# New instruction orders on five engines of a post-norm layer with linear attention and an expert block

## What was changed

A load moved and the lists written in another order.

The same calls are made with the same operands, but for the number of unread `keep_warm` products, 25 behind instead of 29. The load of `W1` goes from third place on ScalarE's queue to fifth on SyncE's, behind `x_tok[0]`. `fold_values` stands directly behind `fold_features`, and the lists of GpSimd, ScalarE, VectorE and TensorE have a new order. Nothing is changed in how slot scalars are made; only the calls of `slots` and `places` stand elsewhere.

```diff
@@ SyncE
             sp.dma_start(x_tok[0][:], d["x"][0].rearrange("(t p) d -> p t d", p=P)).then_inc(s_ld_x[0], 16)
+            sp.dma_start(wf1[:], d["W1"]).then_inc(s_ld_f1, 16)
             sp.dma_start(rw[:], d["rw"]).then_inc(s_ld_r, 16)
@@ GpSimd
             last_as_float(0)
-            low_part(0, 1)
-            index_row(1, 0)
-            places(0, 0)
-            places(0, 1)
-            places(0, 2)
-            index_row(1, 1)
-            index_row(1, 2)
             low_part(1, 1)
+            index_row(1, 1)
+            index_row(1, 2)
             last_as_float(1)
             places(1, 0)
             places(1, 1)
+            places(0, 0)
+            places(0, 1)
+            places(0, 2)
...
@@ ScalarE
-            act.dma_start(wf1[:], d["W1"]).then_inc(s_ld_f1, 16)
...
             feature_weights(0)
+            values(0, 0)
             exps(0, 0)
-            values(0, 0)
+            values(1, 0)
             exps(1, 0)
-            values(1, 0)
             features(0, 0)
-            features(1, 0)
             exps(0, 1)
             values(0, 1)
+            features(1, 0)
+            features(0, 1)
...
             router_silu(0, 0)
             router_in(0, 1)
+            ffn_in(1, 1)
+            high_part(0, 0)
+            router_silu(0, 1)
+            silu_in(0, 0)
+            silu_in(0, 1)
             relu(1, 1, 0)
             relu(1, 1, 1)
-            router_silu(0, 1)
-            silu_in(0, 0)
...
             row_sums(0)
-            slots(0, 0)
+            row_sums(1)
             chosen_exps(0)
+            high_part(1, 1)
             gathered(0, 0)
-            high_part(1, 1)
             gate_silu(0, 0)
+            chosen_exps(1)
             gathered(0, 1)
+            hidden(0, 0)
             gate_silu(0, 1)
-            hidden(0, 0)
-            row_sums(1)
-            chosen_exps(1)
-            hidden(0, 1)
             gathered(1, 0)
             gate_silu(0, 2)
+            slots(1, 0)
+            gate_silu(1, 0)
+            slots(0, 0)
             slots(0, 1)
-            gate_silu(1, 0)
             weighted(0, 0)
...
@@ VectorE
+            constants()
             feature_weights(1)
+            value_weights()
             maxima(0, 0)
-            value_weights()
...
             normalise(1, 1, 0)
+            top(0, 0)
+            where(0, 0)
+            take(0, 0)
             ffn_out(1, 1)
+            top(0, 1)
             sums(1, 1, 1)
-            top(0, 0)
-            take(0, 0)
+            take(0, 1)
             moments(1, 1, 1)
-            top(0, 1)
-            where(0, 0)
-            take(0, 1)
             where(0, 1)
             top(0, 2)
             take(0, 2)
             where(0, 2)
             top(0, 3)
             where(0, 3)
+            top(1, 0)
             last_index_row(0)
-            top(1, 0)
-            turn(0, 0)
-            one_hot(0, 0)
             where(1, 0)
             take(1, 0)
+            one_hot(0, 0)
+            top(1, 1)
             normalise(1, 1, 1)
-            top(1, 1)
-            one_hot(0, 1)
             take(1, 1)
             where(1, 1)
             top(1, 2)
-            gated(0, 0)
+            one_hot(0, 1)
             take(1, 2)
             where(1, 2)
             top(1, 3)
+            gated(0, 0)
+            where(1, 3)
             weights(0, 0)
-            where(1, 3)
...
@@ TensorE
             keep_warm(0, 3, 8)
             fold_features()
-            keep_warm(0, 3, 2)
+            fold_values()
+            keep_warm(0, 3, 1)
             project(0, 0)
-            fold_values()
+            project_values(0, 0)
             project(1, 0)
-            project_values(0, 0)
             project_values(1, 0)
             project(0, 1)
             transpose_features(0, 0)
-            centre_router()
-            transpose_features(1, 0)
+            project_values(0, 1)
             project(1, 1)
             scores(0, 0)
...
             gate_value(0, 1)
             transpose_hidden(0, 0)
+            spread(1)
             gate_value(0, 2)
-            spread(1)
+            gather(1, 0)
             expert_down(0, 0)
-            transpose_hidden(0, 1)
-            gather(1, 0)
-            gate_value(0, 3)
             gate_value(1, 0)
             gate_value(1, 1)
+            gate_value(0, 3)
+            transpose_hidden(0, 1)
+            transpose_hidden(1, 0)
             gather(1, 1)
...
```

More of the change, by code:

```diff
@@ L295, in _ @@
             inv_std(0, 0, 1)
+            inv_std(1, 0, 0)
             inv_std(0, 1, 1)
             residual(1)
-            inv_std(1, 0, 0)
             inv_std(1, 0, 1)
+            low_part(0, 0)
             inv_std(1, 1, 0)
+            index_row(0, 0)
             inv_std(1, 1, 1)
-            low_part(0, 0)
-            index_row(0, 0)
             low_part(1, 0)
@@ L306, in _ @@
             index_row(0, 2)
-            last_as_float(0)
             low_part(0, 1)
             index_row(1, 0)
+            last_as_float(0)
+            low_part(1, 1)
+            index_row(1, 1)
+            index_row(1, 2)
+            last_as_float(1)
+            places(1, 0)
+            places(1, 1)
             places(0, 0)
@@ L321, in _ @@
             places(1, 3)
+            inv_std(2, 0, 0)
             inv_std(2, 0, 1)
-            inv_std(2, 0, 0)
             inv_std(2, 1, 0)
@@ L462, in _ @@
             values(1, 1)
-            features(0, 1)
+            ffn_in(0, 0)
             features(1, 1)
-            ffn_in(0, 0)
-            ffn_in(1, 0)
             relu(0, 0, 0)
             relu(0, 0, 1)
+            ffn_in(1, 0)
+            ffn_in(0, 1)
             relu(1, 0, 0)
-            ffn_in(0, 1)
-            relu(1, 0, 1)
+            router_in(0, 0)
             relu(0, 1, 0)
             relu(0, 1, 1)
-            router_in(0, 0)
-            ffn_in(1, 1)
+            relu(1, 0, 1)
@@ L476, in _ @@
             router_silu(0, 0)
             router_in(0, 1)
+            ffn_in(1, 1)
[3 more added lines that the diff above has]
+            silu_in(0, 1)
             relu(1, 1, 0)
             relu(1, 1, 1)
-            router_silu(0, 1)
-            silu_in(0, 0)
+            high_part(1, 0)
+            high_part(0, 1)
             router_in(1, 0)
-            silu_in(0, 1)
-            high_part(1, 0)
             router_in(1, 1)
             router_silu(1, 0)
-            high_part(0, 0)
@@ L488, in _ @@
             router_silu(1, 1)
             silu_in(1, 0)
-            high_part(0, 1)
             silu_in(1, 1)
             row_sums(0)
-            slots(0, 0)
+            row_sums(1)
             chosen_exps(0)
+            high_part(1, 1)
             gathered(0, 0)
-            high_part(1, 1)
             gate_silu(0, 0)
+            chosen_exps(1)
             gathered(0, 1)
+            hidden(0, 0)
             gate_silu(0, 1)
-            hidden(0, 0)
-            row_sums(1)
-            chosen_exps(1)
@@ L503, in _ @@
-            hidden(0, 1)
             gathered(1, 0)
             gate_silu(0, 2)
+            slots(1, 0)
+            gate_silu(1, 0)
+            slots(0, 0)
             slots(0, 1)
-            gate_silu(1, 0)
             weighted(0, 0)
+            hidden(0, 1)
+            hidden(1, 0)
+            gate_silu(0, 3)
+            gathered(1, 1)
             gate_silu(1, 1)
-            gathered(1, 1)
-            gate_silu(0, 3)
+            weighted(0, 1)
             hidden(0, 2)
-            hidden(1, 0)
@@ L514, in _ @@
-            weighted(0, 1)
-            slots(1, 0)
             slots(1, 1)
+            gate_silu(1, 2)
+            weighted(0, 2)
             weighted(1, 0)
-            gate_silu(1, 2)
+            hidden(0, 3)
             hidden(1, 1)
-            hidden(0, 3)
-            weighted(0, 2)
             gate_silu(1, 3)
+            weighted(0, 3)
             weighted(1, 1)
             hidden(1, 2)
-            weighted(0, 3)
             weighted(1, 2)
@@ L687, in combined @@
                 dve.tensor_reduce(y3[b][:, t, :], sum_bank(b, t).rearrange("p (n d) -> p d n", n=2), AX.X, ALU.add).then_inc(s_y3[b], 1)
+            constants()
             feature_weights(1)
+            value_weights()
             maxima(0, 0)
-            value_weights()
             maxima(1, 0)
             maxima(0, 1)
+            mask_scores(0, 0)
             maxima(1, 1)
-            mask_scores(0, 0)
-            mask_scores(1, 0)
             denominators(0, 0)
@@ L700, in _ @@
             head_sum(0, 0, 1)
+            mask_scores(1, 0)
             sums(0, 0, 0)
+            moments(0, 0, 0)
+            mask_scores(0, 1)
+            normalise(0, 0, 0)
             denominators(1, 0)
-            moments(0, 0, 0)
             reciprocals(1, 0)
@@ L707, in _ @@
             sums(0, 1, 0)
[L708 to L712, removed]
             denominators(0, 1)
             reciprocals(0, 1)
+            moments(0, 1, 0)
             head_sum(0, 1, 0)
```

(111 more changed lines are left out.)

## The computation

```python
# attention: q, k -> positive features, causal running sums, then a feed-forward block
def _phi(x, omega):
    z = einsum('bhsd,md->bhsm', x, omega) - 0.5 * sum(x * x, -1, keepdims=True)
    z = z - max(z, -1, keepdims=True)
    return exp(z) / sqrt(m) + FEAT_EPS
S_kv, s_k = cumulative(kp * v), cumulative(kp)          # over tokens
attn = (qp @ S_kv / (qp @ s_k + FEAT_EPS)) @ Wo
h = gamma * (x + attn - mu) / sqrt(var + 1e6) + beta
x = _layernorm(x + relu(h @ W1 + b1) @ W2 + b2)
# experts: each of 16 experts picks its 32 best tokens of a sequence
logits = silu(x @ router_w1) @ router_w2
weights, idx = top_k(softmax(logits.T), 32); weights /= sum(weights) + 1e-9
out = (silu(x[idx] @ w1) * (x[idx] @ w2)) @ w3 * weights
x = _layernorm(x + scatter_add(idx, out))
```

## The kernel as it stood

| what | value |
|---|---|
| time, median of 3 runs | 65.35 us (65.33 to 65.52) |
| profiled execution, its time | 65.14 us |
| profiled execution, span of its slowest core | 63.3 us (cores 62.3 to 63.3) |
| TensorE busy | 55.8 us (88%) |
| ScalarE busy | 40.6 us (64%) |
| VectorE busy | 39.3 us (62%) |
| GpSimd busy | 24.6 us (39%) |
| chain that ended last | TensorE 55%, ScalarE 13%, VectorE 12%, DMA 10% |

### Profiler output for the unedited kernel

How to read it: one execution, slowest core, us unless ns; L and a number is a source line. 1 busy time by engine, 2 the same in 40 slices (tenths; PEclk the granted TensorE clock), 3 DMA queues, 4 the chain that set the end, 5 groups by cost and what they waited for, 6 DMA issues and landing times.

```text
span 63.3 us, 1378 instructions; the slowest of 8 cores (62.3 to 63.3 us)
## 1 busy us (share of the span) xinstructions
PE 55.8 (88%) x461; PEld 35.6 (56%) x461; DVE 39.3 (62%) x140; ACT 40.6 (64%) x123; POOL 24.6 (39%) x65
## 2 busy tenths in 40 slices
PE   4999889999999999999999879999998999997000
PEld 1335256789999997997543233317245536776000
DVE  0002433367998878385999899989154636458930
ACT  0632078899702998998448879499999998611000
POOL 6970000003330326233197449990000299602820
PEclk9999999999999999999999999999999999999955
DMA  0798943999999999998300000000000000000022
GB/s 0 201 156 173 271 127 84 270 285 375 417 339 246 295 295 310 305 321 339 124 21 0 0 10 5 0 0 0 0 0 0 10 0 0 0 0 10 0 83 83
DMA packets 3543, 8.16 MB, mean 129 GB/s; under 512 B 464, under 2 KB 2256, under 8 KB 3024
## 3 DMA queue, kind: packets, MB, share of 16 engines
q1 hardware_dynamic: 3104, 7.48, 38.6%
q10 hardware_dynamic: 432, 0.59, 3.5%
HBM read 7.81 MB, written 0.26 MB: 127 GB/s over the span
## 4 chain that ended last, share of the span: by engine, by line
PE 55%; ACT 13%; DVE 12%; DMA 10%; issue 2%; SPq 1%; POOL 1%; POOLq 1%; ACTq 0%
DMA xT<-in_xT 10%; PE bank L975 8%; PE bank L996 7%; PE bank L896 5%; PE bank L858 4%; PE bank L887 4%; PE bank L984 4%; PE bank L911 4%; ACT reluT L376 3%; PE bank L878 3%; PE bank L1013 3%; PE bank L869 3%; DVE idx L631 3%; PE bank L959 3%; PE bank L825 2%; PE bank L921 2%
## 5 line engine op out<-in xcount | busy, mean ns | idle before, releaser
L258 POOL TENSOR_TENSOR rstd<-mv,minus_half 128x1 f32<-128x1 f32 x12 | 6.6, 558 | 15.5 <-DVE mv L596 15.5
L289 POOL TENSOR_SCALAR place<-iota,slot 128x256 fp32r<-128x256 f32 x8 | 7.3, 916 | 7.7 <-ACT slot L426 7.7
L825 PE MATMUL bank<-const-bfloat16-1.0 128*128 128x512 bf16 x29 | 9.3, 449 | 0.8 <-PEq L1170 0.8
L975 PE MATMUL bank<-wgv,xg 128*32 128x512 f32 x64 | 8.1, 600 | 0.5 <-ACT xg L431 0.5
L354 ACT ACTIVATE feat<-bank,negmax 128x128 f32<-128x128 f32 x16 | 4.6, 374 | 2.0 <-DVE negmax L550 2.0
L550 DVE TENSOR_REDUCE negmax<-bank 128x4 f32<-128x512 f32 x4 | 2.8, 692 | 4.6 <-PE bank L858 4.6
L825 PEld LDWEIGHTS bank<-const-bfloat16-1.0 128*128 128x128 bf16 x29 | 2.8, 111 | 4.9 <-issue 4.0
L250 POOL TENSOR_TENSOR resid<-x_tok,b2r 128x256 f32<-128x256 f32 x2 | 1.5, 727 | 9.8 <-DMA b2r<-in_b 9.8
L681 DVE SCALAR_TENSOR_TENSOR yehl<-bank,slot,yehl 128x128 fp32r<-128x128 f32 x8 | 2.8, 350 | 3.6 <-ACT yehl L447 3.6
L996 PE MATMUL bank<-wdn,hT 128*32 128x128 f32 x128 | 4.9, 277 | 0.0
L376 ACT ACTIVATE reluT<-bank,cols 128x128 f32<-128x128 f32 x16 | 4.6, 371 | 0.3 <-PE bank L911 0.3
(11 more groups left out here) (112 smaller groups left out, 127.5 us busy)
## 6 DMA issues: line engine op xcount, KB each, us to landing
wgv<-in_wgv SPq DMA_DIRECT2D x4, 1024.0 KB, 15.7
wdn<-in_wdn SPq DMA_DIRECT2D x4, 512.0 KB, 15.2
xT<-in_xT SPq DMA_DIRECT2D x2, 128.0 KB, 4.7
wf<-in_W ACTq DMA_DIRECT2D x1, 256.0 KB, 6.4
x_tok<-in_x SPq DMA_DIRECT2D x2, 128.0 KB, 6.8
wf<-in_wf SPq DMA_DIRECT2D x1, 256.0 KB, 6.4
out<-outs SPq DMA_DIRECT2D x2, 128.0 KB, 2.1
w_qk<-in_w_qk ACTq DMA_DIRECT2D x1, 192.0 KB, 3.3
```

The source lines that it names most:

```text
L258: pool.tensor_tensor(rstd[n][b][:, t:t + 1], mv[n][b][:, t, 1:2], minus_half[:, t:t + 1], ALU.pow).then_inc(s_rstd[b][t], 1)
L289: pool.tensor_scalar(place[b][:, q, :], iota[:], slot[b][:, 0, q:q + 1], None, ALU.is_equal).then_inc(s_place[b], 1)
L825: pe.matmul(ps(b, n), warm[:, 0:P], warm, start=True, stop=True)
L975: op = pe.matmul(ps(b, q % 2)[j * CAP:(j + 1) * CAP, :], xg[b][:, e * CAP:(e + 1) * CAP], wgv[:, e].rearrange("p n f -> p (n f)"), start=T ...
```

## Forecast, written ahead of the run

The prediction took ScalarE as the limit from 24.1 to 30.3 us and TensorE as the bound behind the gather. A gather 0.9 us earlier, less 0.2 us of waits, gave 0.7 us: 64.6 us, range 63.7 to 65.7.

## Timing with the edit

The edit cost 6.3% of the run time.

The kernel after takes 69.6 us (median of 4 runs, 69.28 to 69.84) against 65.44 us before: a ratio of 1.0626, 95% interval 1.057 to 1.0683. It is slower by 4.2 us. The clock that TensorE is granted differs from execution to execution. In all 292 pairs of neighbouring cores (0 and 1, 2 and 3, ...) whose clock is on record here, both cores of a pair fell or both held, and one fallen pair sets the time of the run; so this text counts pairs. Some executions take 1 to 3% longer though no pair has fallen, and the ratios leave them out.

The account below looks back on a forecast made before the run.

Parts of the forecast that it names:

- The first step: At TensorE's start, weights moved out and value work filling its wait gain about 0.8 us, carried on while TensorE is full.
- The second step: ScalarE, 24.1 to 30.3 us: sequence 1's last ReLUs behind sequence 0's router work; first maximum 1.7 to 2.5 us earlier.
- The third step: On VectorE, sequence 0's one-hot behind sequence 1's work gives back 1.3 us; the gather starts 0.4 to 1.2 us earlier.
- a wait for a table load: Behind the gather on TensorE, the second gathered half stands behind a 1.28 us Exp table load; 0.2 us lost.
- The other side: Sequence 1's logits too late for VectorE's order, table loads opening 0.6 us of TensorE gaps: 65.9 us; slower chance 0.22.

## Looking back

### Why the prediction was wrong

The main cause of the measured outcome is the granted clock of TensorE. In the kernel after it falls on 15 of 16 pairs of neighbouring cores; in the traced execution it went from 1.00 to 0.81 at about 10 us and stayed there until TensorE's work ended. What makes it fall is the start of the new order: there the value fold (0.49 us of small products) stands directly behind the feature fold, with one unread product fewer, and the value projection of sequence 0 stands ahead of sequence 1's projection. With the start of before put back into the kernel after, no pair of 24, in six runs, fell. Three of these runs took 64.3 to 64.6 us and the others 65.9 to 66.1 us, so the fall costs about 5 us of the 69.6 us.

- **The first step, that work drawn into TensorE's wait at the start is a gain that is carried on, failed.** The time was won at first: TensorE's third projection began at 9.12 us instead of 9.91 us, near the 0.8 us that was forecast (medians of the eight cores: 8.6 against 9.7 us). But the step took the clock of before, 1.00 while TensorE worked, for granted and put its loss at nothing. The same order that won this time made the clock fall, and from there on TensorE, 88% of the chain, lost more. Against core 0 of the kernel with the start put back, on the slowest core after, the first maximum of the expert search came 2.2 us later (31.51 against 29.32 us), the one-hot for the gather 2.6 us (38.16 against 35.56 us), and the last reduction on VectorE 5.4 us (62.80 against 57.44 us).
- **The wait was also not everyone's.** The wait for the second half of xT was read on the slowest core before, and stood on three cores of eight there. With W1's load moved alone it was gone, and the three runs without a fallen pair took 65.03, 65.28 and 66.5 us, against 65.06 us before: no gain to be seen.
- **The second step, sequence 0's router earlier by ScalarE's order, was right in kind and too large.** At full clock, with the start put back, the maximum came at 29.32 us instead of 30.36 us, 1.0 us earlier where 1.7 to 2.5 were forecast. Of that 0.4 us was there at the third projection already (9.53 against 9.91 us).
- **The third step, what VectorE gives back ahead of the one-hot, was right in kind and too large as well.** From the maximum to the one-hot it took 6.24 us instead of 5.59 us, 0.65 us more where 1.3 were forecast. The one-hot came 0.4 us earlier, at the low end of the 0.4 to 1.2 us forecast. Behind it 0.2 us was to be lost to a wait for a table load, and 0.3 us was won. So the last reduction came at 57.44 us instead of 58.13 us, 0.7 us earlier. That is the sum of the prediction, but by luck, as its terms missed in both directions. These are readings of one core in each kernel; the medians of the eight cores give 0.9 us for the maximum, 0.3 us for the one-hot and 0.55 us for the last reduction.
- **The other side was sought in the wrong place.** A slower time was priced at 65.9 us, by late logits of sequence 1 and gaps from table loads. In the chain that ended last in the kernel after ScalarE has 1% and no table load; TensorE has 88%.

What the start's order does, by itself: with W1's load moved alone 1 of 16 pairs fell; with the fold moved as well 6 of 20, and with one unread product also left out 14 of 20; leaving out that product with the fold in place 0 of 16; the whole start of after 14 of 16. These counts come from three chips. On one chip 14 of 16 and 14 of 20 stand against 0 of 24 with the start put back, and on another 6 of 20 against 0 of 16; 6 against 14 of 20 is a comparison of two chips. A wait put in for W1 brought the kernel after from 15 of 16 to 7 of 24, W1's load put back to 16 of 24. That the loads beside it are the cause is not borne out, since a core of before held 1.00 with 383 GB/s from 8.1 to 10.3 us, and both cores of a pair fell in the kernel after with 92 and 60 GB/s. Nor is a TensorE without a pause enough, as that same core of before had none, or needed: with the fold moved, four cores fell that had stopped for 0.26 us at about 8 us. Whether longer pauses protect is not settled: with the wait put in, the only pair of the trace that fell was the only one with a core that did not stop.

The Trainium skill, on the page "TensorE: Matmul & The Clock Gate", section "Seeing it yourself", describes a peak-current limiter that sets the clock to 13/16, which is 81.2%, of 2.4 GHz once three cores of a die run dense products, depends on the data, and is not tripped by operands of all ones. The trace's 0.81 agrees with that figure, and the unread products here are products of ones. The page has it take the whole die; here it took pairs of cores, as when cores 0 and 1 fell and cores 2 and 3 held in one execution, and on that the measurement decides.

Open is why the chip answers to this order. The kernel after and the same kernel with the start put back have done the same products of real data by the end of the third projection, on the cores read here both without a pause from the first projection on. They differ in where the 0.49 us of the value fold, the value projection of sequence 0 and the unread products stand, and in how many unread products there are. That the old order smooths what the limiter sees is argued, not shown. Nothing in the profile measures current.

### What to carry to other kernels

Read the granted clock of all cores before any other row of a kernel that got slower, and read it for the trace of before as something that the change can lose, not as a constant. In a kernel that keeps TensorE full on all cores, the order of its products can decide its clock. Here a start whose main edit moves 0.49 us of small products out from between two projections cost about 5 us, and putting it back kept the gain of the rest, 1.8% (interval 0.9 to 2.8%). So try the start of a kernel and the rest of a new order apart, and count fallen pairs, not only times.

### What the hardware showed that was not expected

The granted clock has a third value besides 1.2 and 2.4 GHz, 0.81 of full. In every trace that has it, it comes between 9 and 12 us and holds until the end of TensorE's work (10.3 to 62.8 us on the slowest core after). One pair in a run without a trace had a mean of 0.87 and may have fallen later. The value comes to pairs of neighbouring cores and to some executions only, with a share that ran from 0 of 116 pairs to 15 of 16 by the order of the first ten microseconds.
